# A Mamba2 layer with a normalised linear layer behind it: the order of work at the change of batch, and of the first output weights, is altered

## What was changed

Five things are moved; no arithmetic is added or taken away.

- At slot 56 SyncE issues all eight pieces of the input ahead of the weights of slot 57 (before: the weights came behind the first pair of pieces).
- At slot 56 GpSimd computes `xdtd` (`decayed`) ahead of the mask. The low parts of slot 56's two weight tiles, which GpSimd made at the end of slot 55, are now made in slot 56 behind the squares.
- At slot 56 ScalarE makes the high parts of output rows 2 and 3 behind its read of the first projected tile, no longer at the slot's end.
- At slots 56 and 120 VectorE computes the mean square of the slot before ahead of the split of output rows 2 and 3, no longer behind it.
- In the start the first step's output rows are loaded later (rows 2 and 3 in slot -2, rows 4 and 5 in slot -1), and their high and low parts have slots of their own: the low parts of rows 0 and 1 are made in slot -3, before in slot -4.

```diff
--- before.py
+++ after.py
@@ -263,8 +263,10 @@
                         -4: [(0, "turn_sums"), (1, "log"), (1, "steps")], -3: [(1, "turn_dt")], -2: [(1, "sums")],
                         -1: [(1, "turn_sums")]}
         W_FIRST = (-SLOTS,)
-        FIRST_O = {-5: range(0, 2), -3: range(2, 4), -2: range(4, 6), 0: range(6, 8)}
-        FIRST_O_SPLIT = {-4: range(0, 2), -3: range(2, 4), -1: range(4, 6), 1: range(6, 8)}
+        FIRST_O = {-5: range(0, 2), -2: range(2, 4), -1: range(4, 6), 0: range(6, 8)}
+        FIRST_O_HIGH = {-4: range(0, 2), -2: range(2, 4), 0: range(4, 6), 1: range(6, 8)}
+        FIRST_O_LOW = {-3: range(0, 2), -2: range(2, 4), 0: range(4, 6), 1: range(6, 8)}
+        SWITCH = (G - 1) * SLOTS
         FIRST_SILU_SLOT = -3
         SPLIT_AHEAD = {-2: 1, -1: 1}
 
@@ -373,13 +375,10 @@
 
                     sp.wait_ge(proj_mm, PT * G)
                     for kt in range(KT):
-                        if kt == 1:
-                            load_w(next_tiles(sl))
                         cols = slice(kt * T, (kt + 1) * T)
                         sp.dma_start(hThi[:, kt].bitcast(F32), hT_d[0][:, cols]).then_inc(hT_ld[kt], 16)
                         sp.dma_start(hTlo[:, kt].bitcast(F32), hT_d[1][:, cols]).then_inc(hT_ld[kt], 16)
-                if sl.q0 != (G - 1) * SLOTS:
-                    load_w(next_tiles(sl))
+                load_w(next_tiles(sl))
                 if sl.q0 == -5:
                     sp.wait_ge(hT_hi, 2 * KT)
                     sp.dma_start(hT_d[0], flat(ohi[:, KT:2 * KT]).bitcast(F32)).then_inc(hT_st, 16)
@@ -869,6 +868,8 @@
                     for j in now[max(i, early):i + 1]:
                         leave_projection(sl, j)
                     split_w(then[max(i, 1 if input_late else w_first):i + 1])
+                    if i == 0 and input_late:
+                        split_o(sl, range(2, HT))
                     if i == 1 and sl.proj and sl.k == X_SILU_SLOT and sl.q0 >= 0:
                         silu_low_x(sl)
                 if sl.q0 == FIRST_SILU_SLOT:
@@ -878,11 +879,11 @@
                 if sl.q0 == -1:
                     chunk_decays(sl.at(1))
                     decays(sl.at(1))
-                if sl.cur and sl.q0 >= SLOTS and sl.k < 2:
+                if sl.cur and sl.q0 >= SLOTS and sl.k < 2 and not input_late:
                     split_o(sl, range(sl.k * HT + 2, (sl.k + 1) * HT))
                 if sl.proj and sl.k == X_SILU_SLOT:
                     silu_gate(sl)
-                split_o(Slot(0), FIRST_O_SPLIT.get(sl.q0, ()))
+                split_o(Slot(0), FIRST_O_HIGH.get(sl.q0, ()))
                 if sl.q0 == LAST + 1:
                     split_sign(range(RING))
                 if sl.q0 == LAST + 2:
@@ -975,10 +976,12 @@
                 w_first = 1 if sl.q0 in W_FIRST else 0
                 split_w(next_tiles(sl)[:w_first])
                 first_stages(sl, {"norm": norm_root})
+                if sl.q0 == SWITCH:
+                    decayed(sl)
                 if sl.next:
                     mask_inputs(sl.at(1))
                     mask(sl.at(1))
-                if sl.cur and leaves(sl):
+                if sl.cur and leaves(sl) and sl.q0 != SWITCH:
                     decayed(sl)
                 if sl.cur:
                     skip(sl)
@@ -993,7 +996,10 @@
                     split_sign(range(2))
                 if sl.q0 == LAST + 2:
                     split_sign(range(3, KT))
-                split_w(next_tiles(sl)[w_first:])
+                if sl.q0 == SWITCH:
+                    split_w(next_tiles(sl.at(-1)))
+                if sl.q0 != SWITCH - 1:
+                    split_w(next_tiles(sl)[w_first:])
 
             def ffn_scale(f):
 
@@ -1279,13 +1285,16 @@
                 if input_late:
                     split_o(sl, range(2))
                 convolve(sl, conv[0 if input_late else 1:])
+                square_first = sl.q0 in (SWITCH, LAST)
+                if square_first:
+                    mean_square(sl.at(-1))
                 if sl.cur and sl.q0 >= SLOTS and sl.k < 2:
                     split_o(sl, range(sl.k * HT + 2, (sl.k + 1) * HT))
                 feed_forward(sl, norm=only(range(LATE, B * U), centre))
                 first_stages(sl, {"turn": input_lo, "logits": dt_abs, "steps": dt_steps,
                                   "turn_dt": dt_by_token, "sums": sums_by_token, "turn_sums": sums_by_head})
-                split_o(Slot(0), FIRST_O_SPLIT.get(sl.q0, ()))
-                if sl.prev and sl.k % 2 == 0:
+                split_o(Slot(0), FIRST_O_LOW.get(sl.q0, ()))
+                if sl.prev and sl.k % 2 == 0 and not square_first:
                     mean_square(sl.at(-1))
                 feed_forward(sl, turn=only(range(LATE, LATE + 1), turn))
                 if sl.q0 == X_SILU_SLOT:
```

## The program it belongs to

```python
proj = layernorm(x) @ in_proj_w.T                  # 512 -> 8192 gate + 8192 x + 1024 B + 1024 C + 128 dt
gate, xBC, dt = split(proj)
xBC = silu(causal_conv4(xBC) + conv_b)             # per channel
x_, B, C = split(xBC)
dt = clip(softplus(dt + dt_bias)); cs = cumsum(dt * A)      # in chunks of 128 tokens
y  = (C B^T * exp(cs_l - cs_s) * tril) @ (x_ * dt)          # within a chunk
y += C @ state * exp(cs)                                    # state carried from chunk to chunk
y  = (y + x_ * D) * silu(gate)
y  = y * rsqrt(mean_of_group(y^2) + eps) * norm_w
x  = x + y @ out_proj_w.T
x  = x + (layernorm(x) @ sign) * softplus(scale)
```

## Baseline

| | before |
|---|---|
| median of 3 runs | 1646.25 us (1646.16 to 1646.5) |
| profiled execution | 1646.42 us, its span 1644.6 us |
| TensorE (PE) busy | 1611.1 us, 98% of the span |
| VectorE (DVE) busy | 1372.5 us, 83% |
| ScalarE (ACT) busy | 1189.9 us, 72% |
| GpSimd (POOL) busy | 1060.1 us, 64% |
| chain that ended last | PE 92%, DVE 3%, ACT 2%, issue 2%, POOL 1% |

### Its profile

The page is one execution under the profiler, slowest core; times in us unless marked ns, Lnnn a source line. Parts: engine busy times, 40 slices in busy tenths (PEclk is TensorE's granted clock), DMA queues, the critical chain, the costliest instruction groups (busy, mean ns, idle before and its releaser), DMA issues.

```text
span 1644.6 us, 28739 instructions
## 1 busy us (share of the span) xinstructions
PE 1611.1 (98%) x9824; PEld 1281.9 (78%) x9824; DVE 1372.5 (83%) x1970; ACT 1189.9 (72%) x2343; POOL 1060.1 (64%) x1051
## 2 busy tenths in 40 slices
PE   6999999999999999999999999999999999999989
PEld 5777777787777878777787777878778787777767
DVE  6779696988969798795987969799796978969797
ACT  4676868677686867867677686877868777686863
POOL 3366675667667576674767667576675657667573
PEclk9999999999999999999999999999999999999989
DMA  4743423434333243433333233243433334342321
GB/s 136 206 129 109 134 87 106 135 105 136 96 121 120 93 136 98 135 116 124 136 105 131 100 114 125 94 131 102 137 115 97 114 104 142 109 137 86 127 78 39
DMA packets 105744, 191.09 MB, mean 116 GB/s; under 512 B 28673, under 2 KB 32129, under 8 KB 105345
## 3 DMA queue, kind: packets, MB, share of 16 engines
q1 hardware_dynamic: 105600, 189.26, 35.7%
HBM read 183.45 MB, written 5.77 MB: 115 GB/s over the span
## 4 chain that ended last, share of the span: by engine, by line
PE 92%; DVE 3%; ACT 2%; issue 2%; POOL 1%; DMA 0%; SPq 0%; DVEq 0%; ACTq 0%; POOLq 0%
PE proj_ps L465 47%; PE out_ps L465 21%; PE y_ps L594 8%; PE st_ps L607 6%; PE y_ps L599 5%; PE xT_ps L570 3%; PE xT_ps L557 1%; PE misc_ps L577 1%; DVE olo L1193 1%; ACT seg L795 0%; PE misc_ps L576 0%; POOL wlo L905 0%; DMA acc<-in_x 0%; ACT whi L712 0%; ACT ohi L811 0%
## 5 line engine op out<-in xcount | busy, mean ns | idle before, releaser
L905 POOL TENSOR_TENSOR wlo<-wraw,whi 128x512 fp32r<-128x512 f32 x288 | 369.3, 1298 | 208.2 <-ACT whi L712 205.6
L465 PE MATMUL proj_ps<-hThi,whi 128*128 128x512 f32 x1152 | 466.1, 405 | 4.5 <-DVE bc L1147 3.0
L465 PE MATMUL proj_ps<-hThi,wlo 128*128 128x512 f32 x1152 | 451.1, 392 | 0.0
L465 PE MATMUL proj_ps<-hTlo,whi 128*128 128x512 f32 x1152 | 449.8, 390 | 0.0
L795 ACT ACTIVATE seg<-seg,dtcs 128x128 f32<-128x128 f32 x1024 | 314.4, 391 | 60.0 <-POOL seg L937 59.8
L965 POOL TENSOR_TENSOR sq<-ysq 128x256 f32<-128x256 f32 x128 | 124.8, 975 | 296.8 <-ACT ysq L776 296.8
L1147 DVE SCALAR_TENSOR_TENSOR xs<-proj_ps,par,xs 128x511 f32<-128x511 f32 (+2 forms) x384 | 286.4, 746 | 13.7 <-ACT xs L741 4.6
L465 PEld LDWEIGHTS proj_ps<-hThi,whi 128*128 128x128 f32 x1152 | 217.0, 188 | 51.0 <-POOL wlo L905 5.7
L465 PEld LDWEIGHTS proj_ps<-hThi,wlo 128*128 128x128 f32 x1152 | 216.7, 188 | 48.1
L465 PEld LDWEIGHTS proj_ps<-hTlo,whi 128*128 128x128 f32 x1152 | 217.3, 189 | 41.9 <-issue 0.7
L465 PE MATMUL out_ps<-ohi,yhi 128*128 128x512 f32 x512 | 232.1, 453 | 0.4 <-issue 0.4
(11 more groups left out here) (182 smaller groups left out, 2819.9 us busy)
## 6 DMA issues: line engine op xcount, KB each, us to landing
wraw<-in_w SPq DMA_DIRECT2D x288, 256.0 KB, 2.9
csb<-cs_scratch SPq DMA_DIRECT2D x128, 512.0 KB, 4.2
oraw<-in_ow SPq DMA_DIRECT2D x122, 256.0 KB, 2.8
out<-acc SPq DMA_DIRECT2D x7, 256.0 KB, 2.0
xs<-in_ow SPq DMA_DIRECT2D x6, 256.0 KB, 3.8
acc<-in_x SPq DMA_DIRECT2D x4, 256.0 KB, 3.7
acc<-in_x SPq DMA_DIRECT2D x1, 1024.0 KB, 7.3
hT_scratch<-ohi SPq DMA_DIRECT2D x1, 1024.0 KB, 5.0
```

The lines of the kernel that those rows point to most:

```text
L465: last = pe.matmul(out, a(kt), m(kt), start=start and kt == 0 and i == 0, stop=stop and kt == n_k - 1 and i == 2)
L905: pool.tensor_tensor(wlo[:, j % RING], wraw[:, j % RING], whi[:, j % RING].bitcast(F32), ALU.subtract).then_inc(w_lo, 1)
```

## On the chip

Change in run time: -0.58%.

| | before | after |
|---|---|---|
| median, first comparison | 1646.22 us (1646.16 to 1646.5, 4 runs) | 1636.64 us (1636.61 to 1637.22, 4 runs) |
| median, timed again | 1646.56 us (1644.73 to 1647.48, 15 runs) | 1637.87 us (1636.58 to 1638.06, 5 runs) |
| span of the first profiled execution | 1644.6 us | 1634.8 us |

The kernel became faster: the ratio is 0.9942 with a 95% interval of 0.9925 to 0.996, and 0.9946 (0.9933 to 0.996) when timed again. That is 9.6 us and 8.7 us, or 0.6% and 0.5% of the time.

The account below looks back on a forecast made before the run. TensorE, busy for 98% of the span, was taken as the bound, so only its waits and the slow clock behind them could be regained: 1646.25 - 5.1 (switch) - 3.0 (start) = 1638.1 us, range 1634.5 to 1642.5 us.

Parts of the forecast that it names:

- The change of batch: At the switch of batches: TensorE's two waits and the slow clock go, less a loss to GpSimd's later work; 5.1 us net.
- later weight splits: At the switch, GpSimd's weight splits and the fourth tile's high part come close to when TensorE wants them; 0.8 us taken off.
- the three terms: At the switch: 2.18 us wait for xdtd, 1.7 us of slow clock, 2.06 us wait for the mean square; 5.9 us.
- xdtd ahead of the rest: At the switch: xdtd's inputs are ready before 760 us, so made ahead it ends TensorE's wait of 2.18 us.
- The slow clock: Behind the xdtd wait the granted clock is 0.58 for 4 us; it goes with the wait, about 1.7 us.
- The mean square ahead of the output rows: At the switch the mean square no longer waits for the split of output rows 2 and 3; 2.06 us.
- The start: Rows 0 and 1's split moves a slot on, ending TensorE's 3.00 us wait; later rows meet nearly full VectorE; 3.0 us.
- The end: At slot 120 the mean square gets 1.8 us earlier, but VectorE has no gap until 1574 us; 0.

## Afterwards

### Why the time fell, and what of the forecast held

The main cause is three waits of TensorE that the new order takes away, 3.00 us in the start and 2.18 and 2.06 us at the change of batch, with the slow clock that followed the first two: net 4.1 us in the start and 4.7 us at the change of batch (4.7 to 4.8 us in three traces of kernels with this order, 5.8 us in a fourth). They were read between the same instructions of TensorE in both traces (133.7 against 129.6 us; 613.3 against 607.1 us, less 1.5 us in the 185 us behind). Less 0.2 us from step 9 to the end, which is within that stretch's scatter of 0.9 us, that makes 8.6 us, and timed again beside the kernel before the gain was 8.7 us. The first comparison had shown 9.6 us; 1.2 us of it lay ahead of any work that was changed.

**The change of batch.** The forecast was that TensorE would no longer wait 2.18 us for xdtd and 2.06 us for the mean square, would be spared 1.7 us of slow clock, and would lose 0.8 us to later weight splits, 5.1 us net. Up to the second of these waits the lead was 6.2 us, near the 5.9 us of the three terms. What was given back was 1.5 us, not 0.8 us, and the greater part in another place than was thought. VectorE takes 2.49 us for the low parts of output rows 0 and 1, beside a weight split of GpSimd; the load of row 3 waits for the second of them, and ScalarE stands 0.97 us for that load, which makes the fourth tile's parts, the mask, the exponentials and the sum into the output late. The fourth tile's low part as TensorE takes it, which the forecast had in mind, makes 0.3 us; the sum into the output, which it had not, makes 1.3 us. This term was mis-sized, as that chain was left out. Nor is it fixed: with only the start put back, and the order at the change of batch as in the changed kernel, those low parts took 1.41 us, ScalarE did not stand for row 3, and 0.6 us was given back.

- *xdtd ahead of the rest*: right. With GpSimd's order put back the wait returned as 2.16 us, and the kernel took 1639.7 us, against 1637.9 us of the changed kernel when timed again.
- *The slow clock*: right for the two traces compared, too sure as a term of the sum. Before, the granted clock was 0.58 in the 4 us behind the 2.18 us wait, close to 1.2 GHz for most of it: matmuls of 512 columns started every 0.43 us, where they start every 0.23 us at full clock. The Trainium skill, TensorE: Matmul & The Clock Gate, section "Wait — 56ns, not 53.3ns?", gives 426.7 ns from start to start at 1.2 GHz and 215.7 ns at 2.4 GHz; the slow one agrees with the trace, the fast one is a little shorter than the 0.23 us here. With the same wait put back (2.16 us) only the first two instructions behind it were slow, and the granted clock of the next 4 us was 1.00. So the 1.6 to 1.7 us are what one execution paid, not a price that goes with the wait.
- *The mean square ahead of the output rows*: the wait of 2.06 us went, but this move was not needed for it. With the mean square put back behind the rows, nothing changed (0.1 us between the same instructions of TensorE), because the high parts of rows 2 and 3 are now made earlier, so that even behind them the mean square was done at 774.1 us, and TensorE's transposes of x, which wait for it, began at 774.5 us. With those high parts put back late and the mean square ahead, the loss was 0.3 us and the wait did not return either, though the low parts of rows 2 and 3 ended only at 776.7 us, 1.9 us behind the start of these transposes: a mean square behind them would have come that late. Either move alone takes the wait away; the forecast gave it to one of them. Both put back at once was not tried, so that the two together are worth the 2.06 us is read from these traces and not measured.
- *What the new order needs*: the forecast took the order of the loads for a detail. It is the condition for the rest. Seen from TensorE's scan in slot 56, GpSimd now has the low part of slot 56's first tile 4.6 us later (0.5 us ahead of the scan's start at 765.8 us before, 4.1 us behind it at 760.3 us after), and a load in the same queue waits for it. With the weights put back ahead of the last six input pieces, the queue stood 8.8 us, TensorE waited 3.24 and 1.45 us for the input and ran at a granted clock of 0.50 to 0.67 for 12 us in the profiled execution. The median was 1644.0 us, only 0.11% under the kernel before.

**The start.** The forecast was 3.0 us, for low parts of output rows that hold up a convolution by 3.47 us, with something given back in slots 0 and 1. It was 4.1 us: the wait of 3.0 us and the slow clock behind it (granted 0.85 and 0.72 in two windows of 4 us before, which by (0.15 + 0.28) x 4 is 1.7 us; 1.00 after), less 0.6 us given back. The term was mis-sized by counting the slow clock nearly away. The way in which something is given back was another, too: the forecast had a nearly full VectorE in slots 0 and 1, but in slot 0 VectorE stood idle for 7.24 us before and 4.20 us after the change. It waited for ScalarE's exponentials, which came 0.6 us later, the high parts of output rows 2 and 3 now being ahead of them, and TensorE's wait ahead of its first scan grew from 0.55 to 1.16 us. With the low parts of rows 0 and 1 alone put back, the whole 4.1 us were lost; with them alone moved in the kernel before, only 2.0 us were gained, as rows 2 and 3 and the weights behind them were late and TensorE waited 2.43 us for the low part of a tile. The later loads are the other half.

**The end.** The forecast was nothing at slot 120, because VectorE has no gap between the mean square and the wait that follows. It held, as far as the scatter of that stretch lets it be seen: 0.2 us more from step 9 to the end, and VectorE without a gap over the 15.4 us to the work that TensorE waits for next. A wait of TensorE of 2.9 us became one of 1.2 us there, and TensorE waited the rest for the next work of VectorE.

**The time.** The forecast was 1638.1 us, in a range of 1634.5 to 1642.5 us; 1636.64 us was measured, and 1637.87 us when timed again. That it came so near is in part luck: the start gave 1.1 us more than its term and the change of batch 0.4 us less, and 1.7 us of slow clock in the latter are what one execution paid. What the forecast left out was the scatter of single executions at the very start: in ten profiles of kernels that do the same until then, TensorE's first matmul began between 10.5 and 12.2 us, and its turn of the second input in slot -7 between 36.8 and 39.1 us.

All of this is a matter of the order in which the work is written: before, VectorE stood 7.86 us for the high parts of rows 2 and 3 while a mean square of 0.14 us, whose sums had been ready since 774.8 us, waited behind until 784.78 us:

```profile
782.08 2.77 DVE L1193 SCALAR_TENSOR_TENSOR olo<-oraw,par,ohi 128x512 fp32r<-128x512 f32 x2 [7.86 <-ACT ohi L811]
784.78 0.14 DVE L1243 TENSOR_SCALAR ms<-xT_ps 128x1 f32<-128x1 f32 x1
```

The Trainium skill, Perfetto Trace Analysis, section "Tensor Engine Instruction (MATMUL, LD_WEIGHTS)", says that ScalarE, VectorE and GpSimd are strictly first in, first out; the trace agrees, by these rows of VectorE.

### What to carry to other kernels

In a kernel whose TensorE is 98% busy, measure between the same instructions of it in both traces: the gain of 4.1 us in the start repeated within 0.1 us that way, where the whole times scatter by 3 us. Check this stretch by stretch: the 185 us behind the change of batch came out at 186.1 or at 185.1 us, and the last 675 us scattered by 0.9 us. Look for the short instruction that another engine waits for and that stands behind a long one waiting for a load, and before moving it, follow every semaphore it frees: moving GpSimd's weight splits was only good with the load that waits for them moved out of the input's way. When several moves aim at the same wait, put each back alone, and then all of them; one of them may be doing nothing.

### What the runs showed of the hardware

- The same wait of TensorE, in the same place, was followed by slow clock or not: 2.18 us and then matmuls 0.43 us apart until 773.5 us (before); 2.17 us and slow ones until 769.9 us (the kernel before with one row split moved); 2.16 us and at once 0.23 us apart (GpSimd's order put back). The Trainium skill, TensorE: Matmul & The Clock Gate, section "What's actually happening", says that the monitor behind the clock runs freely and does not start anew with the kernel, so that the point of a change shifts from run to run; these three traces, each of another kernel, fit it.
- VectorE's low parts of two output rows took 1.41 to 3.47 us for the same two instructions, by what ran beside them: 1.41 us in slot -3 after the change, with GpSimd idle, and 3.47 us in slot -4 before, while many small stores of dt were under way and GpSimd was at work on weights. GpSimd's work goes with a longer time without the stores: for rows 0 and 1 of slot 56, where no dt is stored, they took 1.41 us in two traces with GpSimd idle and 2.46 to 2.50 us in seven in which a weight split of GpSimd began among them. In the tenth, with the start put back, they took 1.41 us and the split beside them 1.85 us in place of 1.29 us. Whether the stores add to it was not tried.
- Until TensorE's first matmul, equal code took 10.5 to 12.2 us in ten profiles.
